# Sums of squares of a graph block: three bf16 parts and one-column matmuls in place of two fp32r parts and full-width matmuls

**Profile.** The page is one execution under the profiler, slowest core; times in us unless marked ns, Lnnn a source line. Parts: engine busy times, 40 slices in busy tenths (PEclk is TensorE's granted clock), DMA queues, the critical chain, the costliest instruction groups (busy, mean ns, idle before and its releaser), DMA issues.

```text
span 722.3 us, 10358 instructions
## 1 busy us (share of the span) xinstructions
PE 711.2 (98%) x3073; PEld 548.8 (76%) x3073; DVE 512.1 (71%) x1253; ACT 338.9 (47%) x671; POOL 262.0 (36%) x325
## 2 busy tenths in 40 slices
PE   8999999999999999999999999999999999999996
PEld 7766888678885788858888588876888668886785
DVE  4849677796677876777867767678677796674625
ACT  6515365244734357252661627515366244743434
POOL 0312653036430463305442055411553035430444
PEclk9999999999999999999999999999999999999999
DMA  8519502764019520296005860076502751011001
GB/s 307 196 63 233 171 0 60 183 139 146 1 58 232 123 109 0 83 236 165 39 0 138 192 193 0 1 180 167 174 0 54 191 133 29 1 29 59 1 1 58
DMA packets 88708, 74.88 MB, mean 104 GB/s; under 512 B 69224, under 2 KB 70128, under 8 KB 88688
## 3 DMA queue, kind: packets, MB, share of 16 engines
q1 hardware_dynamic: 88688, 74.64, 38.2%
HBM read 51.52 MB, written 8.42 MB: 83 GB/s over the span
## 4 chain that ended last, share of the span: by engine, by line
PE 94%; DMA 2%; DVE 1%; issue 1%; POOL 1%; ACT 0%; POOLq 0%; SPq 0%; DVEq 0%
PE bank L881 16%; PE bank L798 16%; PE bank L872 15%; PE bank L852 15%; PE bank L898 14%; PE bank L791 14%; PE bank L772 2%; PE bank L860 1%; DMA adj_sb<-in_adj 1%; DMA dinv_row<-degrees 1%; PE bank L781 1%; PE bank L752 0%; POOL add_lo L437 0%; DVE resid L709 0%; DVE stats L495 0%
## 5 line engine op out<-in xcount | busy, mean ns | idle before, releaser
L881 PE MATMUL bank<-feat,H 128*128 128x512 f32 x512 | 119.0, 392 | 0.0
L798 PE MATMUL bank<-HT,mid 128*128 128x512 f32 x512 | 118.1, 390 | 0.5 <-issue 0.5
L872 PE MATMUL bank<-w,hidT 128*128 128x257 f32 x512 | 113.9, 379 | 0.0
L898 PE MATMUL bank<-mid,HT 128*128 128x512 f32 x496 | 113.7, 389 | 0.0
L798 PEld LDWEIGHTS bank<-HT,mid 128*128 128x128 f32 x512 | 95.9, 188 | 21.3 <-issue 1.3
L852 PE MATMUL bank<-vT,w 128*128 128x512 f32 x256 | 111.3, 592 | 0.4 <-DVE vT L568 0.4
L881 PEld LDWEIGHTS bank<-feat,H 128*128 128x128 f32 x512 | 96.1, 188 | 19.9
L872 PEld LDWEIGHTS bank<-w,hidT 128*128 128x128 f32 x512 | 96.8, 189 | 14.9
L898 PEld LDWEIGHTS bank<-mid,HT 128*128 128x128 f32 x496 | 93.1, 188 | 19.3
L324 ACT ACTIVATE hidT<-bank,b1col 128x512 f32<-128x512 f32 x64 | 43.8, 684 | 126.8 <-PE bank L852 126.8
L791 PE MATMUL bank<-feat,H 128*128 128x512 f32 x448 | 102.7, 389 | 0.0
(11 more groups left out here) (84 smaller groups left out, 810.9 us busy)
## 6 DMA issues: line engine op xcount, KB each, us to landing
adj_sb<-in_adj SPq DMA_DIRECT2D x64, 512.0 KB, 5.3
x_sb<-in_x SPq DMA_DIRECT2D x32, 256.0 KB, 3.4
out<-resid SPq DMA_DIRECT2D x31, 256.0 KB, 2.8
w_row<-in_adj SPq DMA_DIRECT2D x8, 512.0 KB, 6.5
dinv_row<-degrees SPq DMA_DIRECT2D x8, 512.0 KB, 5.4
HT<-H SPq DMA_TRANSPOSE x56, 4.8
w<-in_w2t SPq DMA_DIRECT2D x1, 512.0 KB, 6.3
w<-in_w1t SPq DMA_DIRECT2D x1, 512.0 KB, 6.5
```

The costliest lines, as they stand in the source:

```text
L798: mm = nc.tensor.matmul(banks[g][:, :], mid[:, k, part * D + b * P:part * D + (b + 1) * P], HT[:, k, h * BANK:(h + 1) * BANK], start=(k == ...
L872: mm = nc.tensor.matmul(banks[Q_BANK[j]][:, 0:D + 1], hidT[:, b, j * P:(j + 1) * P], w2[:, b, :], start=(b == 0), stop=(b == HB - 1))
L881: mm = nc.tensor.matmul(banks[P_BANK[j]][:, :], H[:, k, j * P:(j + 1) * P], feat[:, k, :], start=(k == 0), stop=(k == K - 1))
L898: mm = nc.tensor.matmul(banks[S_BANK[j]][:, :], HT[:, k, j * P:(j + 1) * P], mid[:, k, :], start=(k == 0), stop=(k == K - 1))
```

**Timings so far.**

| what | value |
|---|---|
| time, median of 3 runs | 723.79 us (722.62 to 723.87) |
| the profiled execution: its time, its span | 724.11 us, 722.3 us |
| busy share of PE, DVE, ACT, POOL | 98%, 71%, 47%, 36% |
| granted TensorE clock, mean | 0.998 of full speed |
| idle of PE ahead of the sums of squares (L860) | 0.2 us in all |
| subtraction of a half on POOL (L416), median | 1.27 us, 16 times |
| row sum on DVE (L470), mean | 1.38 us, 64 times |
| matmul of p (L881), mean | 392 ns, 119.0 us busy for 512 |

**Computes.**

```python
H  = (adj != 0);  w = adj[n, 0, :]
Dn = 1 / (H @ w)                      # per node
Be = 1 / H.sum(axis=0)                # per hyperedge
conv(x, W, b) = Dn * (H @ (Be * (H.T @ (x @ W.T)))) + b
h = relu(conv(x, W1, b1))             # 1024 x 512
h = (h - mean(h)) * rsqrt(var(h) + 1e-5) * gamma + beta
y = conv(h, W2, b2) + x
out = layernorm(x + y)
```

**Patch.**

`sqsum` is split into three bf16 parts: ACT rounds to bf16, POOL subtracts (in place), ACT rounds the rest, POOL subtracts again. Each half so needs two more steps. `parts` has room for both halves. PE takes the parts as the stationary operand, 128 nodes at a time, against a column of ones, and gets the sums as one column for each 128 nodes: twelve matmuls per half in place of two. The first twelve go behind q's first tile, where the old pair stood ahead of it; the second twelve go behind q's sixth tile, where the old pair stood behind the fourth. DVE's diagonal steps and their tiles are gone; one instruction per half reads the columns, and that of the second half now comes ahead of the third pair of tiles rather than behind the second pair's variance. p now waits for `meansq`.

```diff
-                def split_sum(h):
+                def first_part(h):
                     act.wait_ge(sqsum_set, n * CH * (HB - 1) + (h + 1) * (HB - 1))
...
-                    nc.scalar.activation(parts[:, 0, :], sqsum[:, h, :], ACT.Copy).then_inc(sum_hi, 1)
+                    nc.scalar.activation(parts[:, 0, h, :], sqsum[:, h, :], ACT.Copy).then_inc(sum_first, 1)
+
+                def second_part(h):
+                    act.wait_ge(sum_rest, n * CH + h + 1)
+                    nc.scalar.activation(parts[:, 1, h, :], sqsum[:, h, :], ACT.Copy).then_inc(sum_second, 1)
...
                     if t == HB + 1:
-                        split_sum(0)
-                split_sum(1)
+                        first_part(0)
+                    elif t == T - 2:
+                        second_part(0)
+                first_part(1)
+                second_part(1)
...
                 for h in range(CH):
-                    pool.wait_ge(sum_hi, n * CH + h + 1)
-                    nc.gpsimd.tensor_tensor(parts[:, 1, :], sqsum[:, h, :], parts[:, 0, :].bitcast(F32),
-                                            ALU.subtract).then_inc(sum_lo, 1)
+                    pool.wait_ge(sum_first, n * CH + h + 1)
+                    nc.gpsimd.tensor_tensor(sqsum[:, h, :], sqsum[:, h, :], parts[:, 0, h, :],
+                                            ALU.subtract).then_inc(sum_rest, 1)
+                    pool.wait_ge(sum_second, n * CH + h + 1)
+                    nc.gpsimd.tensor_tensor(parts[:, 2, h, :], sqsum[:, h, :], parts[:, 1, h, :],
+                                            ALU.subtract).then_inc(sum_third, 1)
...
                 def node_sums(h):
                     dve.wait_ge(sum_done, n * CH + h + 1)
-                    for j in range(h * KH, (h + 1) * KH):
-                        i = j % KH
-                        nc.vector.scalar_tensor_tensor(diagonal[:, i, :],
-                                                       banks[SUM_BANK[h]][:, i * P:(i + 1) * P], 1.0 / DH,
-                                                       ident[:], ALU.mult, ALU.mult,
-                                                       accum_out=sumsq[:, j:j + 1]).then_inc(sumsq_set, 1)
-                    dve.wait_ge(sumsq_set, n * K + (h + 1) * KH)
-                    nc.vector.tensor_scalar(meansq[:, h * KH:(h + 1) * KH], sumsq[:, h * KH:(h + 1) * KH], EPS, None,
-                                            ALU.add).then_inc(meansq_set, 1)
+                    nc.vector.tensor_scalar(meansq[:, h * KH:(h + 1) * KH], banks[SUM_BANK[h]][:, 0:KH], 1.0 / DH,
+                                            EPS, ALU.mult, ALU.add).then_inc(meansq_set, 1)
...
                 for i in range(PAIRS):
+                    if i == 2:
+                        node_sums(1)
                     variance(i)
-                    if i == 1:
-                        node_sums(1)
...
                 def sum_squares(h):
-                    pe.wait_ge(sum_lo, n * CH + h + 1)
+                    pe.wait_ge(sum_third, n * CH + h + 1)
                     pe.wait_ge(relu_set, n * T + HB + SUM_BANK[h] - Z_BANK[0] + 1)
-                    for part in range(2):
-                        mm = nc.tensor.matmul(banks[SUM_BANK[h]][:, :], ones[:], parts[:, part, :],
-                                              start=(part == 0), stop=(part == 1))
+                    for i in range(KH):
+                        for part in range(3):
+                            mm = nc.tensor.matmul(banks[SUM_BANK[h]][:, i:i + 1], parts[:, part, h, i * P:(i + 1) * P],
+                                                  ones16[:], start=(part == 0), stop=(part == 2))
                     mm.then_inc(sum_done, 1)
 
-                sum_squares(0)
                 for j in range(K):
+                    if j == 1:
+                        sum_squares(0)
+                    if j == 6:
+                        sum_squares(1)
                     if j == PAIRS:
-                        sum_squares(1)
                         pe.wait_ge(relu_set, (n + 1) * T)
...
-                pe.wait_ge(sumsq_set, (n + 1) * K)
+                pe.wait_ge(meansq_set, (n + 1) * CH)
```

More of the change, by code:

```diff
@@ L87, in graph_kernel @@
         junk = sb("junk", [P, C])
-        diagonal = sb("diagonal", [P, KH, P])
         beta_cols = sb("beta_cols", [P, HB, P])
@@ L97, in graph_kernel @@
         dinvT = sb("dinvT", [K, P])
-        ones = sb("ones", [P, P], F32R)
         scaled_lo = sb("scaled_lo", [P, 2, D])
@@ L101, in graph_kernel @@
         whole = sb("whole", [P, 2, D])
-        parts = sb("parts", [P, 2, BANK], F32R)
+        parts = sb("parts", [P, 3, CH, BANK], BF16)
         gcol = sb("gcol", [P, HB])
@@ L113, in graph_kernel @@
         dinv = sb("dinv", [P, K])
-        sumsq = sb("sumsq", [P, K])
         meansq = sb("meansq", [P, K])
@@ L134, in graph_kernel @@
         ident_zero, ident_set, half_set = sem("ident_zero"), sem("ident_set"), sem("half_set")
-        mean_set, ones_set = sem("mean_set"), sem("ones_set")
+        mean_set = sem("mean_set")
         ident16_set, ones16_set = sem("ident16_set"), sem("ones16_set")
@@ L154, in graph_kernel @@
         relu_set, square_set, sqsum_set = sem("relu_set"), sem("square_set"), sem("sqsum_set")
-        sum_hi, sum_lo, sumsq_set, meansq_set = sem("sum_hi"), sem("sum_lo"), sem("sumsq_set"), sem("meansq_set")
+        sum_first, sum_rest, sum_second, sum_third = (sem("sum_first"), sem("sum_rest"), sem("sum_second"),
+                                                      sem("sum_third"))
+        meansq_set = sem("meansq_set")
         nvar_set, veps_set, rstd_set = sem("nvar_set"), sem("veps_set"), sem("rstd_set")
@@ L309, in graph @@
                     nc.scalar.activation(dinvT[:], banks[7][0:K, 0:P], ACT.Copy).then_inc(dinvT_set, 1)
-                def split_sum(h):
+                def first_part(h):
                     act.wait_ge(sqsum_set, n * CH * (HB - 1) + (h + 1) * (HB - 1))
[L313 to L316, removed]
-                    nc.scalar.activation(parts[:, 0, :], sqsum[:, h, :], ACT.Copy).then_inc(sum_hi, 1)
+                    if not first:
+                        act.wait_ge(sum_done, (n - 1) * CH + h + 1)
+                    nc.scalar.activation(parts[:, 0, h, :], sqsum[:, h, :], ACT.Copy).then_inc(sum_first, 1)
+                def second_part(h):
+                    act.wait_ge(sum_rest, n * CH + h + 1)
+                    nc.scalar.activation(parts[:, 1, h, :], sqsum[:, h, :], ACT.Copy).then_inc(sum_second, 1)
                 if first:
@@ L398, in _ @@
             nc.gpsimd.memset(w2[:, :, D:D + 1], 1.0 / DH).then_inc(mean_set, 1)
-            nc.gpsimd.memset(ones[:].bitcast(F32), 1.0).then_inc(ones_set, 1)
             pool.wait_ge(half_set, 1)
@@ L742, in _ @@
             pe.wait_ge(mean_set, 1)
-            pe.wait_ge(ones_set, 1)
             pe.wait_ge(ones16_set, 1)
```

**Effect.** Run time went up by 1.7%.

The changed kernel takes 736.11 us (735.20 to 736.91, four runs) against 723.83 us (722.62 to 724.02, four runs) beside it: a ratio of 1.0173, 95% interval 1.0155 to 1.0190, so 12.3 us slower. The profiled execution has a span of 733.9 us against 722.3, with a mean granted TensorE clock of 0.999 against 0.998. The clock explains nothing here.

A forecast was written before the change was run, and what follows sets the result against it. PE was taken to bound the kernel where the change acts. 723.8 us plus 6.3 for seven graphs (about +0.9 each) minus 0.5 for the last gave 729.6; the prediction was 729.5 us, range 720 to 735.

The forecast's parts named there:

- TensorE bounds the kernel and the change frees time on it, at most 0.8 us per graph: On PE, twelve one-column matmuls take about 0.33 us against 0.73 for a full-width pair: at most 0.4 us gained per half.
- Against it stands the chain that feeds p, through GpSimd's order: POOL must do a second subtraction of the second half ahead of the first power, delaying the serial POOL, DVE, ACT chain.
- VectorE comes 0.3 to 1.2 us later to the last squares: The first half's extra subtraction on POOL slows DVE's adding of squares, so DVE reaches the last squares 0.3 to 1.2 us later.
- The first power begins 1.2 us later by the second subtraction: On POOL, ACT's rounding (0.7 us) and the subtraction (1.3 us) put the first power at 158.3 instead of 157.14.
- 0.35 us comes back as the power no longer waits beside the preparation of H: POOL's power shortens from 1.07 to 0.70 us, free of DVE's preparation of H, returning about 0.35 us.
- The chain ends about 1.3 us later, +0.9 us per graph: Low parts for p come about 1.3 us later, slack covers 0.3, PE stands still: about +0.9 us in each of seven graphs.
- the slack: Margin between the last low part's end and p's 26th matmul, the first to need it: 0.3 to 0.45 us before the change.
- The last graph gains about 0.5 us: The last graph prepares no H and has more slack, so it gains about 0.5 us.

**Why the prediction missed: the mechanism held, its sizes did not.**

The main cause of the 12.3 us: the change puts a second subtraction of the second half, and the ACT rounding that it needs, ahead of the first power (the reciprocal root of the variance) in GpSimd's program order. The low parts of the scaled q, which the stage p needs, then come 2.1 us later (second graph), and TensorE, which had no idle time in p before, loses about 1.76 us there in each of the first seven of the eight graphs. With that one subtraction moved behind the first power, and nothing else changed, the kernel took 724.3 us instead of 736.1. The first half's extra subtraction adds to it: with that one and its rounding left out, p still lost 1.14 us per graph.

- "TensorE bounds the kernel and the change frees time on it, at most 0.8 us per graph": the direction held, the size did not. With the added GpSimd and ScalarE steps left out, the new sums freed 0.39 us per graph (the kernel took 721.1 us, 2.2 us under the kernel before): 0.12 us as TensorE no longer waits for a subtraction at the end of z, the stage ahead, and 0.27 us in q, the stage with the sums. The 0.73 us taken for an old pair included its last matmul's pipelined end, which the next stage covers; from start to start the two pairs were 0.58 and 0.65 us (150.26 to 150.84, 157.61 to 158.26). The twelves in their places took 0.30 us each, where 0.33 was expected. But q's own 64 matmuls took 13.90 us there in place of 13.54, which took back 0.36 us, and it lies at the seams: the first of them behind each twelve is followed by the next after 0.30 us rather than 0.22, and the last one ahead of the old second pair had been followed after 0.03. In the changed kernel even the 0.39 us are lost: TensorE waits for the first half's third part ahead of the first twelve, and the stage of q is 14.89 us against 14.77. The prediction had no such wait.
- "Against it stands the chain that feeds p, through GpSimd's order": held. TensorE's new waits are for the low parts, 15 times, and for the third part, 8 times.
- "VectorE comes 0.3 to 1.2 us later to the last squares": held. Counted from the start of q's stage they end at 4.95 us against 3.98 before, 0.97 us later, since an addition took 1.65 us beside the first half's extra subtraction. With that subtraction and its rounding left out they ended at 3.98 us again, and the kernel took 729.0 us.
- "The first power begins 1.2 us later by the second subtraction": held, near enough. It begins 1.85 us after the first subtraction ends (157.76 to 159.61) against 0.82 before, 1.03 us more; with the late squares (0.97) and a longer first subtraction (0.31) it begins 2.31 us later (9.19 against 6.88 us).
- "0.35 us comes back as the power no longer waits beside the preparation of H": the first power did shorten, 0.69 us against 1.07, and the second likewise, 0.69 against 1.05. But VectorE's preparation of the next graph's H now lay beside other GpSimd steps: the second half's first subtraction took 1.57 us against 1.26, and the first pair of low parts 1.94 against 1.44. So 0.74 us came back and 0.81 us were lost.
- "The chain ends about 1.3 us later, +0.9 us per graph": this is the step that failed, by its size. The chain ended 2.1 us later (22.29 against 20.19 us from q's start). The terms, 1.2 + 0.3 to 1.2 - 0.35, allow 1.15 to 2.05 us, and a value near the low end was carried on: it leaves about 0.45 us for the late squares, which measured 0.97, and it counts 0.35 us as given back, of which nothing stayed, as the same contention came back on other GpSimd steps. The measured terms are 1.03 + 0.97 + 0.81 - 0.74 = 2.07 us. p began 0.12 us later after q's start, and the slack was 0.45 us; that leaves 1.53 us, the matmul for block 7 began 1.58 us later after p's start (7.45 us against 5.87), and p took 1.76 us longer in all. Over seven graphs that is 12.3 us where 6.3 were forecast: 736.1 us in place of 729.5.
- "The last graph gains about 0.5 us": it lost 0.8 us in q's stage, for TensorE waited longest there for the first half's third part (0.90 us). p did not stall in it, as expected.

**What to carry to other kernels.**

When work is taken off the bounding engine and given to one with idle time, find where it lands in that engine's program order and what stands behind it: 1.16 us of GpSimd work ahead of a serial chain cost 11.8 us over the kernel, and with the same instruction one place later the kernel was 1.0 us slower than before the change. Ask of every chain that feeds the bounding engine how much slack it has; here it was under half a microsecond, and each added step had to be counted at its length beside the other engine's work, not at its length alone. When the terms of a sum have ranges, carry the ranges to the end.

**What the runs showed of the hardware.**

A stall of the matmul stream is shown only in part as idle time: p's group had 5.7 us of idle time and 6.5 us more busy time for the same 512 matmuls, so the starts of matmuls had to be counted for its full size.

One-column bf16 matmuls with 128x128 stationary operands follow each other every 26 ns or so (0.31 us for twelve, from start to start), although each weight load is recorded with 95 to 99 ns and each matmul with 163 to 178 ns.

Contention between VectorE and GpSimd goes both ways. In the last graph, GpSimd's second subtraction of the first half took 2.13 us, beside a residual step on VectorE that had started 0.1 us before it, against a median of 1.16 us:

```profile
682.51 1.22 DVE L617 SCALAR_TENSOR_TENSOR resid<-x_sb,b_row 128x1024 f32<-128x1024 f32 x1
682.61 2.13 POOL L423 TENSOR_TENSOR parts<-sqsum,parts 128x512 bf16<-128x512 f32 x1 [0.74 <-ACT parts L319]
...
684.80 0.45 PE L860 MATMUL bank<-ones,parts 128*128 128x1 bf16 x12 [0.90 <-POOL parts L423]
```

The subtraction ended at 684.74, 1.01 us after the residual step, and TensorE started its twelve matmuls 0.06 us later. At 1.16 us the subtraction would have ended at 683.77, before q's first tile did (683.90), so the 0.90 us of idle time is this contention, seen from TensorE.
